# Two attentions and an expert layer: one VectorE reduction per pair of PSUM banks, and attention outputs stored undivided and transposed

### Which function is being tuned?

```python
def xattn(q_in, ctx):                          # the cross attention
    q, k, v = heads(q_in @ Wq.T + bq), heads(ctx @ Wk.T + bk), heads(ctx @ Wv.T + bv)
    p = softmax(where(mask, q @ k.T / sqrt(16), -1e9))
    return (p @ v).merge_heads() @ Wo.T + bo
def ffn(x):                                    # causal self attention, then four experts
    h = rms(x, n1_w)
    q, k, v = rms(heads(h @ wq.T), qn_w), rms(heads(h @ wk.T), kn_w), heads(h @ wv.T)
    ao = softmax(causal(q @ k.T * 16 ** -0.5)) @ v
    x = x + zero_first_64(ao.merge_heads() @ wo.T)
    xf = rms(x, n2_w)
    wts = top2_normalised(softmax(xf @ gate_w.T))
    return x + zero_first_64(sum(wts[:, e] * expert[e](xf) for e in range(4)))
x = x + xattn(layernorm(x), ctx)
return x + ffn(layernorm(x))
```

### Which lines change?

In the cross attention the two chunks of a unit go to adjacent PSUM banks (even head first), and one reduction reads both. In both attentions the accumulator bank is copied to one of two SBUF slots and stored as it is, undivided and transposed; `natural` is gone. The consumers load a batch in that layout, together with the denominators, broadcast by DMA to the 16 rows of each head. VectorE then takes the reciprocal of the whole [128, 2, 512] tile of denominators and multiplies. The transposes and copies in front of the output projection are gone; `skip` keeps the ring counts a multiple of the banks.

```diff
             def unit_max(mr, at):
                 pair, tt, c = UNITS[at]
-                for e in (1, 0):
-                    bank = mr.take()
...
-                        dve.tensor_reduce(mx[:, tt * HG + 2 * pair + e, c:c + 1], bank[:, 0:WIDE], AX.X, ALU.max)\
-                            .then_inc(m_sems[1], 1)
+                turn = (mr.before + mr.n) // 2 % 2
+                mr.take()
+                mr.take()
+                two = psum[:, turn * 1024:(turn + 1) * 1024].rearrange("p (e n) -> p e n", e=2)
...
+                    at_mx = tt * HG + 2 * pair
+                    dve.tensor_reduce(mx[:, at_mx:at_mx + 2, c], two[:, :, 0:WIDE], AX.X, ALU.max)\
+                        .then_inc(m_sems[1], 2)
...
             def outputs(b, g):
 
-                act.wait_ge(m_sems[0], b * M_U + (M_FIRST + (g - 1) * G_M + 2 * NATURAL_AT + 1))
+                act.wait_ge(o_stored[g % 2], b * (16 * NG // 2) + 16 * (g // 2 + 1))
                 act.wait_ge(pv_done, b * PV_STEPS + (g * NKT + SLOTS))
-                act.activation(o_t[:], pv, ACT.Copy).then_inc(pv_copied, 1)
+                act.activation(o_t[:, g % 2], pv, ACT.Copy).then_inc(pv_copied, 1)
...
+def load_outputs(sp, outputs, first, o_raw, den, sem):
+    for g in range(NG):
+        rows, kt = slice(g % 2 * HG * DK, (g % 2 + 1) * HG * DK), g // 2
+        of_head = outputs[first + g].rearrange("(h r) n -> h r n", r=2 * DK)
+        sp.dma_start(o_raw[rows, kt, :], of_head[:, 0:DK, :]).then_inc(sem, 16)
+        sp.dma_start(den[rows, kt, :], of_head[:, DK:DK + 1, :].to_broadcast([HG, DK, S])).then_inc(sem, 16)
+
+def divide_outputs(v, dve, o_raw, den, ready):
+    v(dve.reciprocal(den, den))
+    dve.tensor_tensor(o_raw, o_raw, den, ALU.mult).then_inc(ready, 1)
...
# self inputs
-            def project_out(sr, mr, copied):
-                sr.wait_released(copied)
-                project(mr, m_sems[0], o_natT, wo, D)
+            def project_out(mr, b):
+                pe.wait_ge(o_ready, b + 1)
+                project(mr, m_sems[0], o_raw, wo, D)
...
             def rows_of_batch(v, mr, b, u, left, uses):
 
+                if left > 1:
+                    outputs(v, b + 2)
                 if left > 0:
                     rows_xn(v, b + 1)
...
# experts, VectorE
                 down(mr, u, 0)
                 if more:
-                    attention_transposed(mr)
+                    outputs(v, b + 1)
                 split_tiles(v, h0, h0_hi, h0_lo, HT, b * S_U + (S_FRONT + S_L1))
                 if more:
-                    rows_x2(v, mr, 1 - u, b + 1, stored)
+                    rows_x2(v, mr, 1 - u, stored)
```

More of the change, by code:

```diff
@@ L113, in take, with skip @@
         return self.banks[(self.n - 1) % len(self.banks)]
+    def skip(self):
+        self.n += 1
     def wait_released(self, n):
@@ L679 @@
         UNITS.append((None, _tt - 1, NWIDE))
-TURN, NATURAL_STEP, ROWS_STEPS = NKT - 7, 3, (NKT - 5, NKT - 3)
+TURN, ROWS_STEPS = NKT - 7, (NKT - 5, NKT - 3)
 PER_STEP = 2
@@ L763, in _ @@
                         load_attention(sp, scr["o"], x, 0, inputs)
[L764 to L768, removed]
+                    sp.wait_ge(pv_copied, b * NG + (g + 1))
+                    sp.dma_start(scr["o"][b * NG + g], o_t[:, g % 2]).then_inc(o_stored[g % 2], 16)
                     if b < B - 1:
@@ L872, in rows_in_place @@
                 sr.wait_released(n)
[L874 to L881, removed]
             def products(b, g, sr, j, scored):
@@ L894, in products, with beside @@
                 last.then_inc(pv_done, 1)
[L896 to L901, removed]
+            def beside(mr, hh, units, at, masked):
+                if units is not None:
+                    chunk(mr, at, units, 1 - hh % 2, masked)
             def first_maxima(masked):
@@ L915, in first_maxima @@
                 pe.wait_ge(kqv_dma[1], KQV)
-                for at in range(AHEAD - 2):
+                for at in range(AHEAD):
                     both(mr, at, 1, masked)
@@ L920, in first_maxima, with heads_of_batch @@
                 rows_in_place(sr, sr.n, 0)
[L921 to L925, removed]
+                for hh in range(HG - 1):
+                    score(sr, 0, hh, 0, masked)
+                assert (mr.n, sr.n) == (M_FIRST, S_FIRST)
+            def heads_of_batch(b, masked, ending):
                 sr = later_ring(pe, s_banks, s_sems, S_U, S_FIRST, b)
-                mr = later_ring(pe, m_banks, m_sems, M_U, M_FIRST - 1, b)
+                mr = later_ring(pe, m_banks, m_sems, M_U, M_FIRST, b)
                 for g in range(NG):
@@ L944, in heads_of_batch @@
                                 pe.wait_ge(mask_max_ready, b + 2)
-                        if j == NATURAL_STEP:
-                            natural(mr, b * NG + g)
+                        score(sr, g, HG - 1, j, masked)
+                        beside(mr, HG - 1, units, at, masked)
+                        scored[j] = sr.n
                         if ending and g == NG - 1 and j == NKT - 1:
@@ L955, in heads_of_batch @@
                         after = (g, j + 1) if j < NKT - 1 else ((g + 1) % NG, 0)
-                        next_scores(sr, mr, *after, (0,), units, at, masked)
+                        score(sr, after[0], 0, after[1], masked)
+                        beside(mr, 0, units, at, masked)
                         if j > 0:
                             products(b, g, sr, j - 1, scored[j - 1])
-                        next_scores(sr, mr, *after, (1, 2), units, at, masked)
-                        opened = at + 1, units
+                        for hh in (1, 2):
+                            score(sr, after[0], hh, after[1], masked)
+                            beside(mr, hh, units, at + 1, masked)
                         if j == NKT - 1:
@@ L966, in heads_of_batch @@
                 if ending:
-                    assert mr.before + b * M_U + mr.n == M_ENDING + 1
+                    assert mr.before + b * M_U + mr.n == M_ENDING
                 else:
@@ L971, in _ @@
             with pe.If(pe.value_load(consts["unmasked"])):
-                opened = first_maxima(False)
+                first_maxima(False)
                 for b in range(B):
-                    heads_of_batch(b, opened, False, b == B - 1)
+                    heads_of_batch(b, False, b == B - 1)
             with pe.Else():
-                opened = first_maxima(True)
+                first_maxima(True)
                 with pe.Fori(0, B - 1) as b:
-                    heads_of_batch(b, opened, True, False)
-                heads_of_batch(B - 1, opened, True, True)
-            natural(last_ring(pe, m_banks, m_sems, M_ENDING + 1), B * NG)
+                    heads_of_batch(b, True, False)
+                heads_of_batch(B - 1, True, True)
         @block.scalar
@@ L1033, in unit_max @@
                 pair, tt, c = UNITS[at]
-                for e in (1, 0):
-                    bank = mr.take()
[L1036 to L1041, removed]
-                        dve.tensor_reduce(mx[:, tt * HG + 2 * pair + e, c:c + 1], bank[:, 0:WIDE], AX.X, ALU.max)\
-                            .then_inc(m_sems[1], 1)
+                turn = (mr.before + mr.n) // 2 % 2
+                mr.take()
+                mr.take()
+                two = psum[:, turn * 1024:(turn + 1) * 1024].rearrange("p (e n) -> p e n", e=2)
+                if pair is None:
+                    dve.tensor_reduce(mx[:, tt * HG:(tt + 2) * HG, c].rearrange("p (q e) -> p e q", e=2),
+                                      two[:, :, 0:HG * REST].rearrange("p e (q n) -> p e q n", n=REST),
+                                      AX.X, ALU.max).then_inc(m_sems[1], 2)
+                else:
+                    at_mx = tt * HG + 2 * pair
+                    dve.tensor_reduce(mx[:, at_mx:at_mx + 2, c], two[:, :, 0:WIDE], AX.X, ALU.max)\
+                        .then_inc(m_sems[1], 2)
             def negate(v, mr):
@@ L1065, in _ @@
             v.end()
-            for at in range(AHEAD - 1):
+            for at in range(AHEAD):
                 unit_max(mr, at)
             for b in range(B):
-                v, mr = Chain(dve, dve_steps, 3 * NG, b), later_ring(dve, m_banks, m_sems, M_U, M_FIRST - 2, b)
+                v, mr = Chain(dve, dve_steps, 2 * NG, b), later_ring(dve, m_banks, m_sems, M_U, M_FIRST, b)
                 v.base = b * v.per + 2
@@ L1110, in stack_of_two @@
     return last
+LOAD_OUTPUTS = 16 * 2 * NG
+def load_outputs(sp, outputs, first, o_raw, den, sem):
[7 more added lines that the diff above has]
+    dve.tensor_tensor(o_raw, o_raw, den, ALU.mult).then_inc(ready, 1)
 def load_attention(sp, attention, x, b, inputs):
-    x_in, o_nat, in_dma = inputs
+    x_in, o_raw, den, in_dma = inputs
     sp.dma_start(x_in, x[b]).then_inc(in_dma, 16)
-    for g in range(NG):
-        sp.dma_start(o_nat[:, :, g * HG * DK:(g + 1) * HG * DK],
-                     attention[b * NG + (g + 1)].rearrange("p t h c -> p t (h c)")).then_inc(in_dma, 16)
```

(128 more changed lines are left out.)

125 lines of the change are left out of this document (37 added, 88 removed).

### Where does the old version spend its time?

The page is one execution under the profiler, slowest core; times in us unless marked ns, Lnnn a source line. Parts: engine busy times, 40 slices in busy tenths (PEclk is TensorE's granted clock), DMA queues, the critical chain, the costliest instruction groups (busy, mean ns, idle before and its releaser), DMA issues. The chain is left out here.

```text
span 3086.1 us, 50035 instructions
## 1 busy us (share of the span) xinstructions
PE 2688.6 (87%) x16582; PEld 1572.1 (51%) x16582; DVE 2038.5 (66%) x4877; ACT 1757.6 (57%) x3180; POOL 320.0 (10%) x144
## 2 busy tenths in 40 slices
PE   5888799999999999999956774688887899999999
PEld 4666433333333333333335553344444788888887
DVE  3455788999888889999337774778776433333332
ACT  3554178888778888888817766556554222222222
POOL 2111100000000000000027675200000000000000
PEclk9999599999999999999968887799999899999999
DMA  5878913333333333332035433333333000000000
GB/s 211 321 286 310 257 40 68 70 76 64 61 62 62 62 62 71 69 75 47 4 121 170 134 130 123 93 80 85 79 81 97 21 28 28 27 28 27 27 4 11
DMA packets 113718, 283.30 MB, mean 92 GB/s; under 512 B 43843, under 2 KB 70515, under 8 KB 109555
## 3 DMA queue, kind: packets, MB, share of 16 engines
q1 hardware_dynamic: 108531, 266.23, 31.9%
q0 software_dynamic: 5008, 14.96, 1.5%
HBM read 165.30 MB, written 113.34 MB: 90 GB/s over the span
## 5 line engine op out<-in xcount | busy, mean ns | idle before, releaser
L1042 DVE TENSOR_REDUCE cross_mx<-psum 128x1 f32<-128x512 f32 x1536 | 960.4, 684 | 93.8 <-PE psum L840 78.6
L1018 ACT ACTIVATE cross_probs<-psum 128x512 f32<-128x512 f32 (+1 forms) x1664 | 860.8, 604 | 208.0 <-PE psum L855 206.3
L855 PE MATMUL psum<-cross_q_stack,cross_k_stack 50*128 50x512 f32 (+1 forms) x1248 | 493.7, 458 | 42.7 <-ACT cross_probs L1018 38.1
L840 PE MATMUL psum<-cross_k_stack,cross_q_stack 50*128 50x512 f32 (+1 forms) x1536 | 503.9, 418 | 0.4 <-DVE cross_mx L1042 0.4
L855 PEld LDWEIGHTS psum<-cross_q_stack,cross_k_stack 50*128 50x128 f32 (+1 forms) x1248 | 205.4, 181 | 460.9 <-ACT cross_probs L1018 392.9
L2045 ACT ACTIVATE expert_h<-psum 128x512 f32<-128x512 f32 x192 | 114.9, 599 | 444.5 <-PE psum L1971 444.4
L892 PE MATMUL psum<-cross_probs,cross_v_aug 128*17 128x512 f32 (+1 forms) x2496 | 331.0, 602 | 0.4 <-ACT cross_probs L1018 0.4
L1766 DVE CUSTOM_DVE_ANT_0 self_junk<-psum,causal_q 128x128 bf16<-128x128 f32 (+3 forms) x534 | 244.9, 487 | 67.4 <-PE psum L1637 29.1
L1749 ACT ACTIVATE self_probs<-psum 128x256 f32<-128x256 f32 (+3 forms) x512 | 196.4, 440 | 124.6 <-PE psum L1713 122.3
L840 PEld LDWEIGHTS psum<-cross_k_stack,cross_q_stack 50*128 50x128 f32 x1536 | 238.1, 188 | 9.7 <-DVE cross_mx L1042 7.0
L1637 PE MATMUL psum<-self_k_stack,self_q_stack 96*128 96x128 bf16 (+3 forms) x534 | 167.0, 321 | 35.8 <-DMA self_vs<-scratch_vs 19.0
(11 more groups left out here) (203 smaller groups left out, 4286.8 us busy)
## 6 DMA issues: line engine op xcount, KB each, us to landing
cross_k_stack<-scratch_k SPq DMA_DIRECT2D x144, 200.2 KB, 7.3
scratch_k<-prep_k_part SPq DMA_DIRECT2D x32, 801.0 KB, 9.3
scratch_q<-prep_q_stack SPq DMA_DIRECT2D x8, 2048.0 KB, 13.3
prep_mask_b<-mask POOLq DMA_DIRECT2D x9, 1601.0 KB, 7.2
scratch_v<-prep_v_aug SPq DMA_DIRECT2D x8, 1768.0 KB, 7.2
self_k_stack<-scratch_ks SPq DMA_DIRECT2D x36, 384.0 KB, 4.2
self_q_stack<-scratch_qs SPq DMA_DIRECT2D x36, 384.0 KB, 4.8
prep_ctx_sb<-ctx_t SPq DMA_DIRECT2D x8, 1601.0 KB, 16.3
```

What stands on the lines that cost most here:

```text
L840: last = mm(out, q_stack[g][half(e), r, t * P:(t + 1) * P], k_stack[g][half(e), r, lo:lo + w], start=not masked, stop=True, skip_group_che ...
L855: mm(bank[0:r, :], k_stack[g][half(hh), hh // 2, j * P:j * P + r], q_stack[g][half(hh), hh // 2, :], start=not masked, stop=True, skip_gro ...
L1018: act.activation(probs[0:r, step % SLOTS, hh, :], bank[0:r, :], ACT.Exp).then_inc(s_sems[1], 1)
L1042: dve.tensor_reduce(mx[:, tt * HG + 2 * pair + e, c:c + 1], bank[:, 0:WIDE], AX.X, ALU.max)\
```

### How long did it take before?

| Stage, window of the profile (us) | length | PE busy | DVE busy | ACT busy | POOL busy | granted PE clock |
|---|---|---|---|---|---|---|
| projections and first maxima, 0 to 470 | 470 | 388.42 | 276.71 | 223.29 | 60.97 | 0.90 |
| cross attention, 470 to 1580 | 1110 | 1039.65 | 930.41 | 885.75 | 3.05 | 0.98 |
| first self inputs, 1580 to 1650 | 70 | 45.41 | 41.77 | 28.07 | 35.42 | 0.78 |
| self inputs, 1650 to 1950 | 300 | 183.84 | 195.57 | 198.80 | 207.90 | 0.78 |
| self attention, 1950 to 2400 | 450 | 379.73 | 340.38 | 248.87 | 4.68 | 0.94 |
| experts, 2400 to 3090 | 690 | 651.55 | 253.61 | 172.85 | 8.02 | 0.98 |

### What happened to the run time?

The kernel now needs 1.8% more time.

The kernel after takes 3150.57 us (median of four runs, 3140.72 to 3154.82), against 3092.01 us before: a ratio of 1.0181, with a 95% interval of 1.0142 to 1.0219. It is slower by 58.6 us.

The account below looks back on a forecast made before the run. The prediction took TensorE to bound the cross attention, and TensorE and VectorE to wait for each other in the self attention; 77 us lost against 57 us saved gave 20 us slower, 3112 us, between 3055 and 3150 us.

Parts of the forecast that it names:

- the mechanism that was forecast: Whole kernel: both attentions gain, the two stages reading their outputs lose, and losses win narrowly, net 20 us slower.
- The sum of the losses: Self inputs and experts: division ahead of rows others wait for, 77 us lost in all.
- the saving: Both attentions: 30 us in the cross attention and 27 us in the self attention, 57 us saved in all.
- The main cause: Self inputs and experts: division in wide VectorE instructions delays the normalised rows; with its wait a batch costs 8.2 us.
- the price of the reciprocal: VectorE's division: 6.7 ns an element, an estimated 6.8 us at 1024 elements.
- The rival that was named: Long reciprocal streams like the product: division 2.5 us, hidden in both stages, kernel near 3030 us; faster by over 0.5%: 0.25.
- Self inputs: Division ahead of normalised rows: 5.6 us a batch, 34 us in six batches, plus 13 us for two prologue batches.
- Experts: Division ahead of the splits delays VectorE's rows by some 3.5 us each, 25 us, and 5 us at the start.
- Self attention: 21.8 us of transposes, 14.9 us of waits before them and the small division go: 27 us saved.
- Cross attention: Bound by TensorE; 22.0 us of transposes plus waits go, halved reductions matter only in first maxima: 30 us saved.
- the first maxima: Start of the cross attention: halving the number of VectorE's reductions saves some 4 us here only.

### Why the prediction had the direction and not the size

The forecast was 20 us slower, 3112 us within 3055 to 3150 us, as the balance of 57 us saved in the attentions and 77 us lost where the division went. Measured is 58.6 us slower, at the very top of that range. The direction came from the mechanism that was forecast. The sum of the losses came out too, 77 us by the profiles, but partly by luck: the self inputs lost 8 us more than forecast and the experts 9 us less. The step that failed is the saving: of 57 us some 20 came, and of the 30 us in the cross attention none.

**The main cause, and the price of the reciprocal: right.** From reciprocals of 4 and 16 elements (178 and 258 ns) the forecast took 6.7 ns an element and 6.8 us for 1024. It is 6.54 us, sixteen times, in the in-order program of VectorE ahead of work that others wait for. With the reciprocal replaced by a multiplication by 1.0 of the same tile (0.68 us), which leaves the outputs undivided, and nothing else changed, the kernel took 3082.39 us, 0.9961 of the kernel before, where the change takes 1.0181. That difference, 68 us, is what the long reciprocals cost; without them the change would have been a small gain. The Trainium skill, in "VectorE: DVE Perf Modes", section "First, the fixed hardware budget", says that a reciprocal is an iterative divide with a repeat count of 8; the trace agrees in kind, with 6.4 ns an element against 1.2 ns for the product.

**The rival that was named: wrong.** A long reciprocal might have streamed like the product, with the price of the short one being start-up, and the kernel would have ended near 3030 us. The measured 6544 ns against 1224 ns settles that.

**Self inputs: 47 us forecast, 55.2 us measured, by other terms.** Forecast were 34 us for six batches at 5.6 us and 13 us for two batches in the prologue. The period of a batch rose from 40.1 to 44.4 us in four of them, 17 us, and went down by 2 us in a fifth. The rest sits at the start. The first rows came 6 us later, and the second batch's rows followed 66.87 us behind them instead of 33.65. In that gap lie the division of the second batch, the division of the third (6.55 and 1.22 us), which the program puts ahead of the second batch's rows, and 15.55 us of waiting for the third batch's denominators. The forecast had the price of the divisions but did not see that the first one in the loop drags a load with it that had only just been issued. With the 6.4 MB of expert weights held back until that load had landed, the wait was still 12.15 us, at 104 GB/s and 0.27 of the DMA engines' time in its last 6 us. The Trainium skill, in "DMA: Bandwidth & Descriptors", section "Rules for kernel authors", says that an outermost dimension smaller than 16 confines a DMA to at most as many engines; the new loads have the four heads outermost, and the trace agrees, with a share of about a quarter. No run loads them in another order.

**Experts: 30 us forecast, 21.4 us measured.** The mechanism holds: TensorE now waits 33.7 us for the divided outputs. The forecast was 5 us at the start and 3.5 us in each of seven batches; by the starts of the normalised rows (`expert_nat`) it was 6.0 us and 2.2 us. With the reciprocal out, the stage took 705.2 us, less than the 708.4 us before.

**Self attention: 27 us forecast, 20.5 us measured.** The transposes and the small division went, and most of their time with them; no run separates the parts.

**Cross attention: 30 us forecast, nothing measured.** The forecast said that TensorE, busy for 1039.65 of 1110 us, bounds this stage, so that its 22 us of transposes and their waits would come off whole, with some 4 us in the first maxima. The first maxima took 48.2 us instead of 47.1, and with the rest three things were wrong. They are read from the starts of ScalarE's copy of the accumulator, one a group; here two groups of the kernel before:

```profile
1048.21 0.60 ACT L998 ACTIVATE cross_o_t<-psum 128x512 f32<-128x512 f32 x1 [0.43 <-PE psum L892]
1084.38 0.60 ACT L998 ACTIVATE cross_o_t<-psum 128x512 f32<-128x512 f32 x1 [0.44 <-PE psum L892]
```

two of the kernel after:

```profile
1035.20 0.60 ACT L981 ACTIVATE cross_o_t<-psum 128x512 f32<-128x512 f32 x1 [0.22 <-PE psum L881]
1071.08 0.60 ACT L981 ACTIVATE cross_o_t<-psum 128x512 f32<-128x512 f32 x1 [0.22 <-PE psum L881]
```

and two of the kernel after with the maxima read bank by bank again:

```profile
1031.38 0.60 ACT L981 ACTIVATE cross_o_t<-psum 128x512 f32<-128x512 f32 x1 [0.21 <-PE psum L881]
1066.98 0.60 ACT L981 ACTIVATE cross_o_t<-psum 128x512 f32<-128x512 f32 x1 [0.22 <-PE psum L881]
```

A group takes 36.17, 35.88 and 35.60 us. A few groups are 1.2 to 1.6 us longer, and in each of these the granted clock falls for a short while. Here are two groups of the kernel before, the second a long one (the columns are window, length, busy time and instructions of PE, PEld, DVE, ACT and POOL, granted clock, DMA share, GB/s):

```profile
753.30:789.50 36.20, 34.54 (x234) 13.06 (x236) 32.43 (x57) 29.73 (x57) 0.00 (x0) 1.00 0.35 66
789.50:827.00 37.50, 36.04 (x234) 13.37 (x234) 32.47 (x57) 29.74 (x57) 0.00 (x0) 0.95 0.33 63
```

These three traces have four, two and one such groups. With the same cross attention as in the kernel after, the run with the expert weights held back and the run with one store at its end held back have five each, so their number varies without a change to this stretch.

First, the transposes were not worth their busy time. The product of one step, the transposes, and the product of the next, in the kernel before:

```profile
1053.35 1.05 PE L892 MATMUL psum<-cross_probs,cross_v_aug 128*17 128x512 f32 x8
...
1055.22 0.66 PE L880 MATMUL psum<-identf,cross_o_t 128*128 128x128 f32 x4
...
1056.24 1.05 PE L892 MATMUL psum<-cross_probs,cross_v_aug 128*17 128x512 f32 x8
```

That step is 2.89 us long, and the same step without transposes, like most steps in all three kernels, 2.60 us: 0.66 us of transposes cost 0.29 us. A part of the rest is time that TensorE otherwise stands idle until ScalarE frees a bank of scores, 0.22 us in the step ahead. Removal and new order of the chunks together gave 0.57 us a group, some 18 us in the 31 groups of the stretch; the transposes were one half of it, and the other half came from two other steps, one of them the last of the group. (The stretch fell by 22.7 us, from 1110.2 to 1087.5 us with the maxima read bank by bank; three fewer of the long groups make up most of the rest.)

Second, the pairs were taken for harmless, and they took 0.28 us a group back, some 9 us; the stretch is 10.4 us longer with them (1097.9 against 1087.5 us), with one more long group. Two banks are now released together, and TensorE waits for that:

```profile
PEld psum L838 <- DVE cross_mx L1027: 43.3, 156, 0.6
```

Most of these 43.3 us replace waits for ScalarE: TensorE's weight loads for the exp scores wait 524.8 us for it with the maxima read bank by bank, and 437.7 us with the pairs. Some 9 us are what is left. They arise where VectorE has something else to do: in the step with its negation TensorE waited up to 0.6 us.

Third, the granted clock fell in the last group, from 1.00 to 0.50 (2.4 to 1.2 GHz). The last group of the kernel before, then of the kernel after, with the group ahead of it:

```profile
1482.30:1517.70 35.40, 33.02 (x201) 11.28 (x199) 16.05 (x30) 29.73 (x57) 0.00 (x0) 1.00 0.02 5
1517.70:1549.20 31.50, 26.44 (x149) 7.69 (x148) 0.68 (x2) 25.74 (x51) 0.00 (x0) 1.00 0.01 5
```

```profile
1467.00:1502.20 35.20, 33.80 (x196) 11.79 (x194) 14.81 (x16) 29.64 (x57) 0.00 (x0) 1.00 0.02 9
1502.20:1549.50 47.30, 44.09 (x145) 10.72 (x144) 0.00 (x0) 26.45 (x51) 0.00 (x0) 0.53 0.02 6
```

Nearly the same work takes 47.3 us instead of 31.5. What sets off the fall stays open. It came about 2 us (1.8 to 2.8) into the last group in all five traces that store the outputs undivided, among them those with the reciprocal out, with the maxima read bank by bank, and with the store of the group ahead held back to 35 us after the fall. So the reciprocal, the pairs and that store are not the cause. Nor is it simply how busy TensorE was in the group ahead: with the maxima read bank by bank it was busy for 32.62 of 35.20 us there, less than in the kernel before, and the clock fell all the same. That the change brings the fall rests on one trace of the kernel before: two of its other runs, of 3107.69 and 3113.36 us, had mean granted clocks of 0.934 and 0.931, against 0.940 in the traced run and 0.921 to 0.925 after, and no trace shows where they lost it.

### What carries over to other kernels?

Price a division by its elements per partition, not by its instructions: spreading denominators over the rows of a transposed tile turned reciprocals of 16 elements into ones of 1024, and a row of 0.26 us into one of 6.54 us. When work moves to an engine that runs in order, look at what stands behind it in the program and at what it must wait for itself; in the first pass of a loop that can be a load issued a moment ago. A busy share near its end does not make an engine the limit: compare one step with and without the work, and halving an engine's instructions by reading two buffers at once also halves how often it gives one back.

### What did the runs show of the hardware that was not expected?

- A multiplication by a constant of 128x1024 fp32 in SBUF took 684 ns, the product of two such tensors 1224 ns, the reciprocal 6544 ns.
- Loads of 128 KB with four heads as the outermost dimension ran at 104 GB/s with 0.27 of the DMA engines' time, and were waited for 12.15 us with the expert weights out of their way.
- The granted clock fell to half about 2 us after a group in which TensorE was busy for 33.80 of 35.20 us, at the same place of the program in five kernels, and did not in the one trace of the kernel before.
